# Eight gathers of every odd chunk fetch fewer rows, and SyncE fetches the rest one row at a time

## The diff under test

In every odd chunk but the last, the gathers of tiles 20 to 27 (the last eight of the second half) cover only the first 127, 126, 125, 123, 122, 120, 116 and 112 partitions. SyncE fetches the other 1, 2, 3, 5, 6, 8, 12 and 16 rows, 53 in a chunk, each with a DMA of its own of 512 bytes, whose source address comes from a register. Two small DMAs bring the senders of the last 16 edges of the eight tiles to one partition; SyncE reads 16 of them to registers for each tile. It does so in its turn of the even chunk before, ahead of the leftover store, the store of the normalised block and the write-back of the window. VectorE waits in addition for these rows before the second half of an odd chunk.

```diff
+SHARED = {20: 127, 21: 126, 22: 125, 23: 123, 24: 122, 25: 120, 26: 116, 27: 112}
+SHARED_LIST = 16
...
+        SHARED_ROWS = sum(P - n for n in SHARED.values())
+        def by_pool(at, b, v):
+            return SHARED[v] if at != CHUNKS - 1 and b == 1 and v in SHARED else P
...
+            def load_list(k):
+                t0, n = min(SHARED) // 2, len(SHARED) // 2
+                for s in range(2):
+                    first = (2 * k + 1) * V + s * T + t0
+                    sp.dma_start(row_list[0:1, :].rearrange("a (t s p) -> a t s p", s=2, p=SHARED_LIST)[:, :, s, :],
+                                 src2[bass.ds(first, n), P - SHARED_LIST:P].unsqueeze(0))\
+                      .then_inc(list_loaded, 16)
+            def gather_rows(k, tiles):
+                for v in tiles:
+                    j = (v - min(SHARED)) * SHARED_LIST
+                    _, nodes = nc.values_load_multi_w_load_instructions(
+                        row_list[0:1, j:j + SHARED_LIST], engines=[mybir.EngineType.SP], min_val=0, max_val=NODES - 1,
+                        skip_runtime_bounds_check_because="an edge's sender is a node")
+                    for p in range(SHARED[v], P):
+                        node = nodes[p - P + SHARED_LIST]
+                        sp.dma_start(rows[1][1][p:p + 1, v - HALF_V, :], table[bass.ds(node, 1), :])\
+                          .then_inc(row_gathered, 16)
...
             load_rows(0, 1, 1)
+            load_list(0)
...
+            for ring in range(RING):
+                sp.wait_ge(proj_saved[ring], 16 * (NODE_GROUPS // RING) + (32 if ring == 0 else 0))
...
                 if has_next(at, 2):
                     load_rows(k + 1, b, None if at is None else at + 2)
+                if b == 0 and at != CHUNKS - 2:
+                    sp.wait_ge(list_loaded, 32 * (k + 1))
+                    if from_chunk(at, 2):
+                        sp.wait_ge(msg_ready, 2 * (c - 1) + 2)
+                    sp.sem_inc(rows_open, 1)
+                    gather_rows(k, sorted(SHARED))
+                    if at != CHUNKS - 4:
+                        load_list(k + 1)
                 sp.wait_ge(left_ready, c + 1)
...
-                        pool.indirect_dma_start(rows[b][h][:, v - h * HALF_V, :], None, table[:, :],
-                                                bass.IndirectOffsetOnAxis(ap=idx[b][:, v:v + 1], axis=0))\
+                        n = by_pool(at, b, v)
+                        pool.indirect_dma_start(rows[b][h][0:n, v - h * HALF_V, :], None, table[:, :],
+                                                bass.IndirectOffsetOnAxis(ap=idx[b][0:n, v:v + 1], axis=0))\
...
                         dve.wait_ge(gathered[b][h], 16 * HALF_V * k + 16 * len(last_tiles(at, h)))
+                        if b == 1 and h == 1:
+                            dve.wait_ge(row_gathered, 16 * SHARED_ROWS * (k + 1))
```

More of the change, by code:

```diff
@@ L137, in build @@
         idx = [sb(f"idx{b}", [P, V], I32) for b in range(2)]
+        row_list = sb("row_list", [1, P], I32)
         one_hot = [sb(f"one_hot{b}", [P, V, WINDOW]) for b in range(2)]
@@ L226, in build @@
         rows_ready = sem("rows_ready")
+        list_loaded = sem("list_loaded")
+        row_gathered = sem("row_gathered")
+        rows_open = sem("rows_open")
         cast_ready = sem("cast_ready")
```

## The computation

```python
xs = s @ W_up0 / f32(MUL) ** 0.5                       # 12500 nodes
xv = jnp.einsum('nmc,mk->nkc', v, W_up1) / f32(MUL) ** 0.5
ss = xs[senders]                                       # 400000 edges
vv = xv[senders]
m0 = w[:, 0] * ss
m1 = w[:, 1][:, :, None] * ss[:, :, None] * Y1[:, None, :]
m2 = w[:, 2][:, :, None] * vv
m3 = w[:, 3] * (jnp.einsum('emc,ec->em', vv, Y1) / SQ3)
...
msg_s = jax.ops.segment_sum(mid_s, receivers, num_segments=num_nodes)
msg_v = jax.ops.segment_sum(mid_v, receivers, num_segments=num_nodes)
...
x = _layernorm(x + out / AVG)
```

## Where the time went without the edit

| | |
|---|---|
| time, median of 2 runs | 3987.35 us (3986.58 to 3988.11) |
| the profiled execution | 3986.56 us |
| its span | 3984.8 us |
| GpSimd busy | 2953.5 us (74%), 3141 instructions |
| TensorE busy | 3115.0 us (78%) |
| VectorE busy | 2668.8 us (67%) |
| ScalarE busy | 1534.4 us (39%) |
| DMA queue of the gathers | 100000 packets, 205.00 MB, 19.0% of 16 engines' span |
| DMA queue of SyncE (`q1`) | 140944 packets, 51.98 MB, 5.1% |

### Profiler output for the unedited kernel

How to read it: one execution, slowest core, us unless ns; L and a number is a source line. 1 busy time by engine, 2 the same in 40 slices (tenths; PEclk the granted TensorE clock), 3 DMA queues, 4 the chain that set the end, 5 groups by cost and what they waited for, 6 DMA issues and landing times. The chain is left out here.

```text
span 3984.8 us, 57568 instructions
## 1 busy us (share of the span) xinstructions
PE 3115.0 (78%) x15285; PEld 2152.8 (54%) x15508; DVE 2668.8 (67%) x6621; ACT 1534.4 (39%) x2441; POOL 2953.5 (74%) x3141
## 2 busy tenths in 40 slices
PE   6777877777778778787877777777777788787776
PEld 5555555555555555555555555555555555555554
DVE  5666666667666666766666676666676667666666
ACT  3333323443434344343334433434443433443432
POOL 3777777777777777777777777777777777777775
PEclk8988888898889888888889888988888988888988
DMA  7222222222222222222222222222222222222221
GB/s 224 57 60 60 60 59 58 64 64 63 63 63 63 62 64 63 63 64 63 62 63 63 64 63 64 62 62 63 64 64 63 63 63 62 64 63 63 64 64 52
DMA packets 253887, 263.71 MB, mean 66 GB/s; under 512 B 113469, under 2 KB 203730, under 8 KB 253730
## 3 DMA queue, kind: packets, MB, share of 16 engines
q0 software_dynamic: 100000, 205.00, 19.0%
q1 hardware_dynamic: 140944, 51.98, 5.1%
q10 hardware_dynamic: 12914, 6.40, 0.5%
HBM read 241.29 MB, written 28.21 MB: 68 GB/s over the span
## 5 line engine op out<-in xcount | busy, mean ns | idle before, releaser
L545 POOL DMA_INDIRECT rows<-projected,idx x3125 | 2948.9, 944 | 986.1 <-issue 952.2
L671 PE MATMUL w_ps<-w_diag,h 128*128 128x256 f32 x3136 | 952.9, 429 | 451.2 <-DVE msg L1131 443.4
L865 ACT ACTIVATE h<-hid_ps,bias 128x448 f32<-128x448 f32 x896 | 567.4, 633 | 896.0 <-PE hid_ps L652 445.4
L648 PE MATMUL hid_ps<-emb,w_groups 128*128 128x224 f32 x1792 | 557.1, 485 | 314.1 <-DVE emb L1050 296.9
L692 PE MATMUL win_ps<-msg,one_hot 128*64 128x256 f32 x6250 | 799.9, 388 | 0.0
L1110 DVE TENSOR_TENSOR dot<-rows,own_ps 128x1344 f32<-128x1344 f32 (+1 forms) x225 | 346.8, 1541 | 601.0 <-DMA rows<-projected,idx 600.4
L671 PEld LDWEIGHTS w_ps<-w_diag,h 128*128 128x128 f32 x3136 | 666.5, 219 | 149.6 <-issue 36.7
L648 PEld LDWEIGHTS hid_ps<-emb,w_groups 128*128 128x128 f32 x1792 | 469.5, 271 | 413.1 <-issue 348.8
L692 PEld LDWEIGHTS win_ps<-msg,one_hot 128*64 128x64 f32 x6250 | 400.4, 136 | 472.6 <-issue 326.3
L1041 DVE TENSOR_TENSOR one_hot<-iota_base,row_ps 128x1792 f32<-128x1792 f32 x112 | 226.4, 2021 | 392.3 <-PE win_ps L692 382.4
L1122 DVE TENSOR_TENSOR msg<-w_ps,rows 128x256 f32<-128x256 f32 (+1 forms) x896 | 345.2, 385 | 176.1 <-PE w_ps L671 176.1
(11 more groups left out here) (126 smaller groups left out, 2462.7 us busy)
## 6 DMA issues: line engine op xcount, KB each, us to landing
rows<-projected,idx POOLq DMA_INDIRECT x3125, 2.5
old_sum<-node_sum SPq DMA_DIRECT2D x112, 64.0 KB
node_sum<-new_sum SPq DMA_DIRECT2D x112, 64.0 KB
ln_in<-node_sum SPq DMA_DIRECT2D x98, 64.0 KB, 1.9
node_sum<-in_x SPq DMA_DIRECT2D x1, 6250.0 KB
out_nodes<-ln_out SPq DMA_DIRECT2D x97, 64.0 KB
x_ring<-in_x ACTq DMA_DIRECT2D x24, 256.0 KB, 4.4
projected<-proj SPq DMA_DIRECT2D x24, 256.0 KB, 4.4
```

What stands on the lines that cost most here:

```text
L545: pool.indirect_dma_start(rows[b][h][:, v - h * HALF_V, :], None, table[:, :], bass.IndirectOffsetOnAxis(ap=idx[b][:, v:v + 1], axis=0))\
L648: last = nc.tensor.matmul(bank[:, j * GROUP:(j + 1) * GROUP], w0_groups[:, q, :, :].rearrange("p s f -> p (s f)"), emb[:, :], start=True, ...
L671: last = nc.tensor.matmul(bank[:, 2 * P * j:2 * P * (j + 1)], h2[b][:, t * P:(t + 1) * P], w2_diag[:, :], start=False, stop=j == len(pairs ...
L865: nc.scalar.activation(to[:, i * HCOL:(i + 1) * HCOL], hid_ps[n % 2][:, 0:HCOL], ACT.Silu, bias=bias01[:, layer:layer + 1]).then_inc(hid_c ...
```

## Timing with the edit

The kernel now needs 4.8% more time.

The changed kernel takes 4179.57 us (median of 2 runs, 4177.35 to 4181.78) against 3987.35 us: 1.0482 times as long, 95% interval 1.0437 to 1.0527. It is slower by 192 us. The span of its profiled execution is 4175.6 us, 190.8 us over that of before.

What follows compares the result with a forecast made beforehand. GpSimd was taken as the bound, its gathers and issue time filling 3901 us of the span. About 18 us saved on gathers, with SyncE's added work covered, gave 3987 - 18 = 3969 us, range 3930 to 4020.

Steps and rivals of the forecast that it cites:

- GpSimd bounds the kernel, and what a gather costs reaches the end: GpSimd's 3125 gathers and issue time, back to back, fill 3901 us of the span; VectorE's slack lets the gain through.
- A gather's time lies between fixed and proportional to its rows: GpSimd's 944 ns per gather: all fixed saves nothing, all by row (7.4 ns a row) saves 21.5 us.
- the term put at 18 us saved: GpSimd's gathers in 55 pairs of chunks, 53 rows fewer in each: about 18 us less.
- the bounds: Limits on GpSimd's saving from 53 fewer rows a pair: nothing if gather time is fixed, 21.5 us if all by row.
- SyncE gains 30 to 45 us of work for a pair of chunks and still fits: SyncE's 53 issues, two list loads and 128 register reads a pair fit in its 49 us of waiting.
- its lateness at the window write and the normalisation: SyncE comes late to both in even chunks; window spare time, VectorE's slack and four row buffers should absorb it.
- The strongest way to a slower end: GpSimd handles odd row counts worse: 0.5 us on seven of eight gathers, 193 us, 4180 us; any slowdown over 2%: 0.16.
- The likeliest case of 3969 us: Whole kernel: 18 us saved on GpSimd's gathers reaches the end, SyncE's work stays covered; within 2%: 0.80.

## Looking back

### Why the prediction was wrong

The main cause of the loss: a gather's rows are spread over a number of DMA engines that is the largest divisor, up to 16, of their count, and GpSimd, which bounds the kernel, takes longer the more rows one engine gets. 128 rows are 8 on each of 16 engines and take 944 ns. The counts 127, 126, 125, 123, 122, 120 and 116 put 127, 9, 25, 41, 61, 8 and 29 rows on one engine and take 2549, 988, 1200, 1401, 1675, 986 and 1278 ns. Seven of the eight shortened gathers got longer, by 3.47 us in each of 55 odd chunks together, and the span grew by 190.8 us. With the shorter gathers alone, and no transfer by SyncE, the kernel took 4181.8 us, 1.0481 times as long as before, as with the whole change.

- *GpSimd bounds the kernel, and what a gather costs reaches the end.* Right. GpSimd's busy time grew by 191.6 us and the span by 190.8, with the issue time between gathers unchanged at 952 us.
- *A gather's time lies between fixed and proportional to its rows, near proportional, so 53 rows fewer save about 18 us of at most 21.5.* This is the step that failed: the term put at 18 us saved was 191 us lost. It failed twice. First, the bounds left out that the count's form matters: all 3,125 gathers of before had 128 rows, which the prediction noted, but it drew from it only doubt between zero and 7.4 ns a row. Second, even for counts that divide by 16 most of the time is fixed: 16 rows take 863 ns, 64 take 914, 112 take 938 and 128 take 944, on average 0.7 ns a row from 16 to 128. With three gathers of 112 rows, and 48 rows handed to SyncE, the kernel took 3986.4 us, 0.9995 times as long as before (0.9986 to 1.0005). So there was next to nothing to win by taking rows from a gather while the number of gathers stays.
- *SyncE gains 30 to 45 us of work for a pair of chunks and still fits.* Right. The 53 transfers with all their register reads took 32.3 us, 0.61 us each, and the list loads 1.5 us. SyncE's two main waits fell from 49 to 18 us a pair. With SyncE's transfers alone, beside full gathers, the kernel took 3988.0 us (ratio 0.9999, 0.9990 to 1.0009), so its lateness at the window write and the normalisation was covered, as forecast.
- *The strongest way to a slower end: GpSimd handles counts other than 128 worse, half a microsecond on seven of eight, 4180 us.* This is what happened, 4179.6 us, and it had a chance of 0.16 at most. The agreement to the microsecond is luck: the seven losses run from 0.04 to 1.60 us and have a mean of 0.50. The mechanism was not in it; "odd row counts" is not the criterion, since 122, 126 and 116 lose too, and 125 loses six times less than 127.

The likeliest case of 3969 us needed a measurement of the durations of gathers of other sizes, and there was none in the trace of before. The diff itself held the warning: eight counts, seven of them no multiple of 16, while the chip has 16 DMA engines to share them. The Trainium skill (DMA: Bandwidth & Descriptors, "Why a DMA increments its semaphore by 16 and not by 1") states that the largest number of engines up to 16 that divides the slowest dimension of both access patterns is taken (some direct copies issued by GpSimd excepted), and gives 127 partitions as a case of one engine. The packet sizes of the trace agree: the gather of 127 rows appears as 15 packets of 8 rows and one of 7, that of 112 rows as 16 packets of 7. In GpSimd's time that gather cost 2549 ns against 944.

### What to carry to other kernels

Keep the row count of a gather a multiple of 16: one row less than 128 made it 2.7 times as long. When gathers bound a kernel, fewer gathers would be the lever by these numbers, not fewer rows, since 16 rows still took 863 ns and the 305 ns of issue time in front stayed as they were; that was not tried here. Where all instances of an instruction in a trace have one shape, the trace gives no slope, and a change of shape deserves a wide range that is open on both sides.

### What the runs showed of the hardware

- GpSimd's time for a gather of 512-byte rows, where the largest divisor up to 16 of the row count is under 16: 13.2 ns for each row of one engine (from 61 rows at 1675 ns to 127 at 2549 ns); the other means, from 8 rows on one engine up, lie within 23 ns of that line. Pairs with the same rows per engine agree within 2 ns in one run: 119 and 17 rows (1099 and 1101 ns), 118 and 59 (1640 and 1640), 122 and 61 (1667 and 1666).
- Engines without rows are not left out. They get as many 4-byte entries as a working engine gets rows, 460 packets of 32 bytes for a pair of chunks in the changed kernel, and none where the count divides by 16. GpSimd does not wait for the DMA engines to move the rows: during each of the 55 gathers of 127 rows, 32 packets of the queue start, as many as the full gather before it has, and the next one starts 0.67 to 0.85 us after the instruction of 2.55 us has ended. That GpSimd's time is the writing of these entries (16 x 127 of them for 127 rows) fits this but is argued, not shown.
- Even at 8 rows on one engine, 15 engines are dearer than 16: 120 rows took 986 ns, 128 rows 944 ns, so a divisor under 16 costs some 42 ns by itself.
- Register-addressed transfers of one 512-byte row stood 0.41 us apart on SyncE, and a read of 16 registers took 1.23 us (medians), which makes 0.61 us a row here. 2,915 of them beside full gathers did not slow these (944 ns).
